# Two waits in front of one operation: the order in which they are written, in a recurrent loop

## The chip, the cores and the metric

The kernel runs on one core of a Trainium2 chip. The metric is the device time of one execution in microseconds. A core has engines that run side by side, each with its own instruction stream: PE (TensorE, matmuls; PEld is its loading of weights), DVE (VectorE), ACT (ScalarE), POOL (GpSimd) and SP (SyncE, which starts the DMAs here). They meet through semaphores: an operation raises one when it ends, and an operation elsewhere is held until the semaphore has reached a number.

## The reference, cut to what matters

Two layers follow each other on an input of 2 sequences, 1024 positions and 256 features. The first is a modulated linear map and a gated feed-forward net whose inputs and weights are rounded to a 4-bit grid in blocks of 16. The second is a recurrence over the positions and a feed-forward net of which each row uses one of 32 experts. The recurrence sets the time:

```python
def step(carry, xp_t):
    c, h = carry
    gates = xp_t + h @ Wr
    f, o, g = jnp.split(gates, 3, axis=-1)
    sf = jax.nn.sigmoid(f)
    c_new = c * sf + (1.0 - sf) * jnp.tanh(g)
    h_new = jax.nn.sigmoid(o) * jnp.tanh(c_new)
    return ((c_new, h_new), h_new)
_, hs = jax.lax.scan(step, (c0, h0), jnp.swapaxes(x_proj, 0, 1))
```

Each of the 1024 steps needs the `h` of the step before.

## The kernel before, in words

The positions are cut into 16 chunks of 64 (`CH` = 16, `STEPS` = 64). In a chunk's tile of 128 rows lie 64 positions of both sequences. While the loop runs the 64 recurrent steps of chunk c, the same engines also do, in small pieces written behind each step (`background`), the first layer of chunk c + 1 and the expert net of chunk c - 1 (and the rest of c - 2). No scheduler decides anything: each engine's stream is the order of the code, and the table of which piece stands at which step is in the code.

One step s of the recurrence, for the two halves m of the 256 features (`KD` = 2):

- PE, `recurrent`: 36 matmuls of 128 x 32 columns into the PSUM tile `gates` (line 334). The first 8 need the first half of the high part of `h` (semaphore `hi_ready`), the next 8 the second half, the next 8 the low part (`lo_ready`); with these the sums for f and g are complete (`gf_done`, once for each half). The last 12 make the sums for o (`o_done`).
- ACT, `gate_functions`: two sigmoids `fold` (line 609, one for each half, raising `gf_ready`), one sigmoid `so` (line 613, after `o_done`), two tanh `tc` (line 617, one for each half, after `c_ready`).
- DVE, `cell`: two scans that write `cells` (line 824, one for each half, raising `c_ready`), two products that write the high part of `h` (line 833, after `tc_ready`, raising `hi_ready`), the full product into `hist` (line 835, `h_ready`), a copy that keeps the new cell state in `fold` for the next step (line 837, raising `u_kept`), and the low part of `h` (line 840, `lo_ready`).

The step's input part is put into `gates` ahead of time, for 4 steps at once (`SEED` = 4): in a step that 4 divides, DVE copies the next four steps' f and g inputs (`seed_gf`, line 809, raising `gf_seeded`) behind its scans and the o inputs (`seed_o`, line 814) at its end; a chunk's first four steps are seeded two steps before the chunk begins.

So two operations of the loop have two waits. The first gate matmul of a step that 4 divides waits for `gf_seeded` and `hi_ready` (lines 340 and 343). The first scan of every step waits for `u_kept` and `gf_ready` (lines 820 and 822). A third, the low part of `h`, waits for `h_ready` and `hi_ready` (lines 838 and 839).

Line 391 is the last matmul of a piece of the expert net's first product (`first`): four matmuls at line 390 and this one; such a piece stands behind 16 steps of a chunk, the steps 24 to 31 among them. Line 399 is the expert net's second product, two matmuls here for each piece.

Of the kernel before, what the change touches and what calls it, by code (L numbers as in the profile page):

```python
# [26 lines left out]
def build(nc, x, xt, condt, w_mod, w_gu, w_down, wk, wr, router, router_b, w1, b1, w2, b2, out):  # L27
# [3 lines left out]
    STEPS = P // B  # L31
# [16 lines left out]
    SEED = 4  # L48

    with ExitStack() as ctx:  # L50
# [6 lines left out]
        def sem(name):  # L57
            return ctx.enter_context(nc.semaphore(name))
# [96 lines left out]
        gf_seeded, o_seeded = sem("gf_seeded"), sem("o_seeded")  # L155
# [3 lines left out]
        c_ready, u_kept, hi_ready, h_ready, lo_ready = (sem("c_ready"), sem("u_kept"), sem("hi_ready"), sem("h_ready"),  # L159
                                                        sem("lo_ready"))  # L160
# [93 lines left out]
        def _(pe):  # L254
# [73 lines left out]
            def recurrent(c, s):  # L328
                col = s % RING * BLOCK
                st = c * STEPS + s  # L330

                def pair(bk, lane, g, w, piece, m, k):
                    sums = gates[:, bk, col:col + BLOCK].rearrange("p (r q) -> p r q", q=LANE)
                    return pe.matmul(sums[:, :, lane * B:(lane + 1) * B],  # L334
                                     wr_h[:, w, k, g * D + m * P:g * D + (m + 1) * P],
                                     h16[:, s % 2, piece, k].unsqueeze(1).to_broadcast([P, REP, B]),
                                     start=False, stop=True, skip_group_check=True)

                if s % SEED == 0:
                    pe.wait_ge(gf_seeded, c * (STEPS // SEED) + s // SEED + 1)  # L340

                for k in range(KD):
                    pe.wait_ge(hi_ready, KD * st + k + 1)
                    for m in range(KD):
                        for w in (HIGH, LOW):
                            pair(m, 0, 2, w, HIGH, m, k)
                            pair(m, 1, 0, w, HIGH, m, k)

                pe.wait_ge(lo_ready, st + 1)
                for m in range(KD):  # L350
                    for k in range(KD):
                        pair(m, 0, 2, HIGH, LOW, m, k)
                        mm = pair(m, 1, 0, HIGH, LOW, m, k)
                    mm.then_inc(gf_done, 1)


                if st == 0:
                    pe.wait_ge(o_seeded, 1)
                elif s % SEED == 1 and s + SEED - 1 < STEPS:
                    pe.wait_ge(o_seeded, c * (STEPS // SEED) + s // SEED + 2)  # L360
                elif s == STEPS - 1 and c + 1 < CH:
                    pe.wait_ge(o_seeded, (c + 1) * (STEPS // SEED) + 1)
                for a, w in PARTS:
                    for m in range(KD):
                        for k in range(KD):
                            mm = pair(2, m, 1, w, a, m, k)
                mm.then_inc(o_done, 1)
# [155 lines left out]
            for c in range(CH):  # L523
                if c == 1:
                    pe.wait_ge(in_small, 64)
                    pe.wait_ge(in_w1, 16)
                    pe.wait_ge(in_w2, 16)
                for s in range(STEPS):
                    recurrent(c, s)
                    background(c, s)  # L530
            m = CH - 1
# [173 lines left out]
        def _(v):  # L705
# [101 lines left out]
            def seed_gf(s):  # L807
                at = s % RING * BLOCK
                v.tensor_copy(gates[:, :KD, at:at + SEED * BLOCK].rearrange("p m (a r) -> p m a r", r=BLOCK)[:, :, :, :3 * B],  # L809
                              xp_gf[:, :, s:s + SEED]).then_inc(gf_seeded, 1)  # L810

            def seed_o(s):
                at = s % RING * BLOCK
                v.tensor_copy(gates[:, 2, at:at + SEED * BLOCK].rearrange("p (a r) -> p a r", r=BLOCK)[:, :, :W],  # L814
                              xp_o[:, s:s + SEED]).then_inc(o_seeded, 1)

            def cell(c, s):
                st = c * STEPS + s
                ahead = s + SEED if s % SEED == 0 and s + SEED < STEPS else 0 if s == STEPS - 2 and c + 1 < CH else None
                v.wait_ge(u_kept, st + 1)  # L820
                for m in range(KD):
                    v.wait_ge(gf_ready, KD * st + m + 1)
                    half = fold[:, m * B:(m + 1) * B].rearrange("p b i q -> p (b i) q")
                    v.tensor_tensor_scan(cells[:, m * B:(m + 1) * B].rearrange("p b i -> p (b i)"), half[:, :, 0], half[:, :, 1],  # L824
                                         0.0, ALU.subtract, ALU.mult).then_inc(c_ready, 1)
                if ahead is not None:
                    if ahead == 0:
                        v.wait_ge(xp_ready, 3 * (c + 2))
                    seed_gf(ahead)
                nxt = h16[:, (s + 1) % 2]  # L830
                for m in range(KD):
                    v.wait_ge(tc_ready, KD * st + m + 1)
                    v.scalar_tensor_tensor(nxt[:, HIGH, m], so[:, m], H_SCALE, tc[:, m], ALU.mult, ALU.mult).then_inc(hi_ready, 1)  # L833
                h = hist[:, c % 2, :, s::STEPS]
                v.scalar_tensor_tensor(h, so[:], H_SCALE, tc[:], ALU.mult, ALU.mult).then_inc(h_ready, 1)  # L835
                v.wait_ge(c_ready, KD * (st + 1))
                v.tensor_copy(fold[:, :, 1, 0], cells[:, :, NODE - 2]).then_inc(u_kept, 1)  # L837
                v.wait_ge(h_ready, st + 1)
                v.wait_ge(hi_ready, KD * (st + 2))
                v.tensor_tensor(nxt[:, LOW], h, nxt[:, HIGH], ALU.subtract).then_inc(lo_ready, 1)  # L840
                if ahead is not None:
                    seed_o(ahead)
# [109 lines left out]
            for c in range(CH):  # L952
                for s in range(STEPS):
                    cell(c, s)
                    background(c, s)
# [47 lines left out]
```

## Time and profile before

| | us |
|---|---|
| median of 3 runs | 1852.89 (1851.87 to 1852.92) |
| the profiled execution | 1850.74 |
| its span, first to last instruction | 1848.7 |
| PE busy | 1679.1 (91%) |
| DVE busy | 1107.1 (60%) |
| ACT busy | 836.5 (45%) |
| mean granted TensorE clock | 0.958 of full speed |

The first 84 us prepare the weights and the first chunk; the recurrent loop runs from 83.8 to 1816.0 us; the rest is the last chunk's expert net. The starts of PE's instructions are recorded, the ends of its matmuls are modelled. The profile also shows instructions of the sequencer of an engine, in which the engine itself does nothing; a DVE or PE name with a q behind it is such a row.

### The profile page before, as it was taken

How to read it: one execution, taken by the hardware profiler on the slowest of the kernel's cores; microseconds unless marked ns; L12 is line 12 of the kernel's file. 1: busy time of each engine (PE TensorE's matmuls, PEld its weight loads, DVE VectorE, ACT ScalarE, POOL GpSimd, SP SyncE). 2: the span in 40 equal slices, each digit the busy share in tenths (PEclk: the TensorE clock that was granted, in tenths of full speed). 3: DMA queues.
4: the chain of work that ended last, by engine and by line, in shares of the span. 5: the costliest groups of instructions: out<-in, count | busy, mean ns of one | idle time of the engine just before them, and what ended most of it. 6: DMA issues, size and time to landing. Idle time of an engine off the chain costs nothing.

```text
span 1848.7 us, 96765 instructions
## 1 busy us (share of the span) xinstructions
PE 1679.1 (91%) x40057; PEld 1373.9 (74%) x40057; DVE 1107.1 (60%) x8425; ACT 836.5 (45%) x5624; POOL 11.5 (1%) x12
## 2 busy tenths in 40 slices
PE   2578799999999999999999999999999999999898
PEld 1467687777778777777777777777777778777776
DVE  8665565656656565665656566565656666565441
ACT  1244445454444545444444544444454444545342
POOL 2000000000000000000000000000000000000000
PEclk9876699999999999999999999999999999999688
DMA  4000000000000000000000000000000000000000
GB/s 188 7 4 9 3 3 9 4 12 4 12 3 4 12 4 12 3 12 3 4 12 3 12 3 12 4 4 12 4 12 4 12 3 4 9 6 4 6 4 7
DMA packets 9560, 20.76 MB, mean 11 GB/s; under 512 B 1536, under 2 KB 7712, under 8 KB 8864
## 3 DMA queue, kind: packets, MB, share of 16 engines
q1 hardware_dynamic: 9120, 14.58, 2.3%
q8 instruction: 314, 5.14, 1.2%
q14 instruction: 126, 1.03, 0.2%
HBM read 12.48 MB, written 2.10 MB: 8 GB/s over the span
## 4 chain that ended last, share of the span: by engine, by line
PE 74%; ACT 11%; DVE 11%; issue 4%; DMA 0%; SPq 0%; DVEq 0%
PE gates L334 58%; DVE h L833 7%; ACT so L613 6%; ACT tc L617 5%; PE mm_b L390 4%; PE mm_a L390 2%; PE turn_a L390 2%; PE mm_b L391 1%; PE mm_b L323 1%; PE turn_b L399 1%; PE mm_c L290 1%; PE mm_a L290 1%; PE mm_a L391 1%; PE turn_b L381 1%; PE mm_a L323 1%
## 5 line engine op out<-in xcount | busy, mean ns | idle before, releaser
L334 PEld LDWEIGHTS gates<-h,wr_h 128*128 128x128 f16 x36864 | 1001.3, 96 | 372.1 <-DVE h L833 251.8
L334 PE MATMUL gates<-h,wr_h 128*128 128x32 f16 x36864 | 1096.0, 177 | 112.8 <-DVE h L833 64.1
L609 ACT ACTIVATE fold<-gates 128x6 f32<-128x6 f32 x2048 | 285.0, 178 | 785.0 <-PE gates L334 785.0
L824 DVE TENSOR_TENSOR_SCAN cells<-fold 128x10 f32<-128x10 f32 x2048 | 265.2, 171 | 516.1 <-ACT fold L609 509.3
L833 DVE SCALAR_TENSOR_TENSOR h<-so,tc 128x2 f16<-128x2 f32 x2048 | 260.8, 161 | 167.8 <-ACT tc L617 147.4
L617 ACT ACTIVATE tc<-cells 128x2 f32<-128x2 f32 x2048 | 306.6, 196 | 3.0 <-DVE cells L824 3.0
L613 ACT ACTIVATE so<-gates 128x4 f32<-128x4 f32 x1024 | 177.2, 173 | 126.5
L399 PE MATMUL turn_b<-w_s,hid 128*128 128x256 f32 x512 | 175.7, 430 | 0.0
L840 DVE TENSOR_TENSOR h<-hist,h 128x4 f16<-128x4 f32 x1024 | 165.9, 162 | 3.3 <-issue 3.3
L837 DVE COPY fold<-cells 128x4 f32<-128x4 f32 x1024 | 166.9, 163 | 0.0
L835 DVE SCALAR_TENSOR_TENSOR hist<-so,tc 128x4 f32<-128x4 f32 x1024 | 161.9, 158 | 0.0
L390 PE MATMUL mm_b<-hist,w_s 128*128 128x128 f32 x496 | 87.8, 301 | 0.0
L399 PEld LDWEIGHTS turn_b<-w_s,hid 128*128 128x128 f32 x512 | 80.0, 194 | 1.3
L309 PE MATMUL mm_c<-wdown_t,hq_t 128*128 128x256 f32 x192 | 67.2, 437 | 0.7 <-ACT hq_t L581 0.7
L390 PEld LDWEIGHTS mm_b<-hist,w_s 128*128 128x128 f32 x496 | 66.3, 194 | 0.5
L809 DVE COPY gates<-xp_gf 128x48 f32<-128x48 f32 x256 | 49.9, 195 | 5.4 <-ACT xp_gf L593 5.1
L290 PE MATMUL mm_a<-wgu_t,oq_t 128*128 128x256 f32 x128 | 47.0, 457 | 0.7 <-ACT wgu_t L555 0.7
L390 PE MATMUL mm_a<-hist,w_s 128*128 128x128 f32 x256 | 47.1, 309 | 0.0
L814 DVE COPY gates<-xp_o 128x16 f32<-128x16 f32 x256 | 43.5, 170 | 0.0
L290 PE MATMUL mm_b<-wgu_t,oq_t 128*128 128x256 f32 x128 | 43.4, 426 | 0.0
L390 PE MATMUL turn_a<-hist,w_s 128*128 128x128 f32 x240 | 41.4, 295 | 0.0
L629 ACT ACTIVATE hid<-mm_b,b_s 128x128 f32<-128x128 f32 x124 | 37.7, 354 | 4.3 <-PE mm_b L391 4.3
(144 smaller groups left out, 1003.5 us busy)
## 6 DMA issues: line engine op xcount, KB each, us to landing
w_s<-in_w SPq DMA_DIRECT2D x2, 2048.0 KB, 13.8
xt_s<-in_xt SPq DMA_DIRECT2D x16, 128.0 KB, 2.5
x_s<-in_x SPq DMA_DIRECT2D x16, 128.0 KB, 2.1
out<-y_s SPq DMA_DIRECT2D x16, 128.0 KB, 2.0
wq_s<-in_w_gu SPq DMA_DIRECT2D x3, 384.0 KB, 5.6
wr_s<-in_wr SPq DMA_DIRECT2D x1, 768.0 KB, 7.7
wk_s<-in_wk SPq DMA_DIRECT2D x1, 768.0 KB, 9.3
wq_s<-in_w_down SPq DMA_DIRECT2D x2, 352.0 KB, 8.1
```

Source lines behind the costliest of these rows:

```text
L290: mm = pe.matmul(bk[:, a0:a1], oq_t[:, k], wgu_t[:, k, n0 * P + a0:n0 * P + a1], start=(k == 0), stop=(k == KD - 1))
L334: return pe.matmul(sums[:, :, lane * B:(lane + 1) * B], wr_h[:, w, k, g * D + m * P:g * D + (m + 1) * P], h16[:, s % 2, piece, k].unsqueez ...
L390: pe.matmul(dst, w1_s[:, k, b0:b0 + P], hist[:, m % 2, k], start=(k == 0), stop=False)
L399: mm = pe.matmul(turn_b[:, :D], hid[:, q, j], w2_s[:, b0], start=False, stop=(b0 == NB - 1), skip_group_check=True)
L609: act.activation(fold[:, m * B:(m + 1) * B].rearrange("p b i q -> p b (i q)")[:, :, 4:7], gates[:, m, col:col + 3 * B].rearrange("p (q b) ...
L613: act.activation(so[:].rearrange("p k b -> p (k b)"), gates[:, 2, col:col + W], ACT.Sigmoid, scale=1.0 / GATE_SCALE).then_inc(o_ready, 1)
L617: act.activation(tc[:, m], cells[:, m * B:(m + 1) * B, NODE - 1], ACT.Tanh).then_inc(tc_ready, 1)
L824: v.tensor_tensor_scan(cells[:, m * B:(m + 1) * B].rearrange("p b i -> p (b i)"), half[:, :, 0], half[:, :, 1], 0.0, ALU.subtract, ALU.mul ...
L833: v.scalar_tensor_tensor(nxt[:, HIGH, m], so[:, m], H_SCALE, tc[:, m], ALU.mult, ALU.mult).then_inc(hi_ready, 1)
L835: v.scalar_tensor_tensor(h, so[:], H_SCALE, tc[:], ALU.mult, ALU.mult).then_inc(h_ready, 1)
L837: v.tensor_copy(fold[:, :, 1, 0], cells[:, :, NODE - 2]).then_inc(u_kept, 1)
L840: v.tensor_tensor(nxt[:, LOW], h, nxt[:, HIGH], ALU.subtract).then_inc(lo_ready, 1)
```

## The change

Only the order of two waits in the code changes, at two places. In `recurrent` the wait for `gf_seeded` now stands behind the first wait for `hi_ready` and in front of the same matmul. In `cell` the wait for `u_kept` now stands behind the first wait for `gf_ready` and in front of the same scan. No operation is added, removed or moved, and every operation waits for the same semaphores and numbers as before.

```diff
-                if s % SEED == 0:
-                    pe.wait_ge(gf_seeded, c * (STEPS // SEED) + s // SEED + 1)
-
                 for k in range(KD):
                     pe.wait_ge(hi_ready, KD * st + k + 1)
+                    if k == 0 and s % SEED == 0:
+                        pe.wait_ge(gf_seeded, c * (STEPS // SEED) + s // SEED + 1)
                     for m in range(KD):
                         for w in (HIGH, LOW):
                             pair(m, 0, 2, w, HIGH, m, k)
...
             def cell(c, s):
                 st = c * STEPS + s
                 ahead = s + SEED if s % SEED == 0 and s + SEED < STEPS else 0 if s == STEPS - 2 and c + 1 < CH else None
-                v.wait_ge(u_kept, st + 1)
                 for m in range(KD):
                     v.wait_ge(gf_ready, KD * st + m + 1)
+                    if m == 0:
+                        v.wait_ge(u_kept, st + 1)
                     half = fold[:, m * B:(m + 1) * B].rearrange("p b i q -> p (b i) q")
```

In the built program an operation holds one wait; a second one gets an instruction of its own in front of it, which the engine's sequencer handles. In the lists below, the names in brackets stand in the order in which the engine's stream meets them: the last is on the operation, the ones ahead of it on instructions of their own (`x2`, `x7` are rows that repeat).

PE's stream around the start of chunk 0's step 4, before:

```order
L334 MATMUL gates<-h,wr_h 128x16x2 [waits lo_ready]
L334 MATMUL gates<-h,wr_h 128x16x2 x19
L334 MATMUL gates<-h,wr_h 128x16x2 [waits hi_ready,gf_seeded]
L334 MATMUL gates<-h,wr_h 128x16x2 x7
L334 MATMUL gates<-h,wr_h 128x16x2 [waits hi_ready]
```

and now:

```order
L334 MATMUL gates<-h,wr_h 128x16x2 [waits lo_ready]
L334 MATMUL gates<-h,wr_h 128x16x2 x19
L334 MATMUL gates<-h,wr_h 128x16x2 [waits gf_seeded,hi_ready]
L334 MATMUL gates<-h,wr_h 128x16x2 x7
L334 MATMUL gates<-h,wr_h 128x16x2 [waits hi_ready]
```

The separate instruction now carries `gf_seeded`, and the matmul `hi_ready`, as the ninth matmul always did.

DVE's stream in chunk 0's step 0 (the scan has the name SCALAR_TENSOR_TENSOR here), before:

```order
L824 SCALAR_TENSOR_TENSOR cells<-fold 128x10 [waits gf_ready,u_kept]
L824 SCALAR_TENSOR_TENSOR cells<-fold 128x10 [waits gf_ready]
L809 COPY gates<-xp_gf 128x2x4x6
L833 SCALAR_TENSOR_TENSOR h<-so,tc 128x2 [waits tc_ready] x2
L835 SCALAR_TENSOR_TENSOR hist<-so,tc 128x4
L837 COPY fold<-cells 128x4 [waits c_ready]
L840 TENSOR_TENSOR h<-hist,h 128x4 [waits hi_ready,h_ready]
```

and now:

```order
L824 SCALAR_TENSOR_TENSOR cells<-fold 128x10 [waits u_kept,gf_ready]
L824 SCALAR_TENSOR_TENSOR cells<-fold 128x10 [waits gf_ready]
L808 COPY gates<-xp_gf 128x2x4x6
L833 SCALAR_TENSOR_TENSOR h<-so,tc 128x2 [waits tc_ready] x2
L835 SCALAR_TENSOR_TENSOR hist<-so,tc 128x4
L837 COPY fold<-cells 128x4 [waits c_ready]
L840 TENSOR_TENSOR h<-hist,h 128x4 [waits hi_ready,h_ready]
```

Only the first scan's two waits have changed places; the low part of `h` keeps its two.

## Rows read from the trace of the kernel before

**Rows 1.** The page: span, and shares of the chain that ended last.
```profile
span 1848.7 us, 96765 instructions
...
PE 74%; ACT 11%; DVE 11%; issue 4%; DMA 0%; SPq 0%; DVEq 0%
```
**Rows 2.** That chain in order of time: start us, us, what.
```profile
902.25 0.17 ACT so L613
902.42 0.13 ACT tc L617
...
902.58 0.17 DVE h L833
...
902.80 1.08 PE gates L334 x36
```
**Rows 3.** Timeline, an ordinary step: start us, us, engine, line, operation, idle before.
```profile
901.85 0.28 ACT L609 ACTIVATE fold<-gates 128x6 f32<-128x6 f32 x2 [0.59 <-PE gates L334]
...
902.06 0.68 PE L399 MATMUL turn_b<-w_s,hid 128*128 128x256 f32 x2
902.13 0.26 DVE L824 TENSOR_TENSOR_SCAN cells<-fold 128x10 f32<-128x10 f32 x2 [0.22 <-ACT fold L609]
902.25 0.17 ACT L613 ACTIVATE so<-gates 128x4 f32<-128x4 f32 x1
902.34 0.30 ACT L617 ACTIVATE tc<-cells 128x2 f32<-128x2 f32 x2
...
902.58 0.25 DVE L833 SCALAR_TENSOR_TENSOR h<-so,tc 128x2 f16<-128x2 f32 x2 [0.19 <-ACT tc L617]
...
902.79 0.96 PEld L334 LDWEIGHTS gates<-h,wr_h 128*128 128x128 f16 x36 [0.46 <-DVE h L833]
902.80 1.06 PE L334 MATMUL gates<-h,wr_h 128*128 128x32 f16 x36
```
**Rows 4.** Timeline, first and last of 255 boundaries into a fourth step.
```profile
90.17 0.25 DVE L833 SCALAR_TENSOR_TENSOR h<-so,tc 128x2 f16<-128x2 f32 x2 [0.19 <-ACT tc L617]
...
90.45 0.98 PEld L334 LDWEIGHTS gates<-h,wr_h 128*128 128x128 f16 x36 [0.75 <-issue]
90.48 1.05 PE L334 MATMUL gates<-h,wr_h 128*128 128x32 f16 x36 [0.68 <-DVE h L833]
...
1809.72 0.26 DVE L833 SCALAR_TENSOR_TENSOR h<-so,tc 128x2 f16<-128x2 f32 x2 [0.19 <-ACT tc L617]
...
1810.00 0.98 PEld L334 LDWEIGHTS gates<-h,wr_h 128*128 128x128 f16 x36 [0.52 <-issue]
1810.03 1.05 PE L334 MATMUL gates<-h,wr_h 128*128 128x32 f16 x36
```
**Rows 5.** Timeline, a boundary behind a matmul of line 391.
```profile
895.86 0.25 DVE L833 SCALAR_TENSOR_TENSOR h<-so,tc 128x2 f16<-128x2 f32 x2 [0.19 <-ACT tc L617]
...
895.97 0.23 PE L391 MATMUL mm_b<-oh_tb,spread 32*128 32x128 bf16 x1
...
896.12 0.96 PEld L334 LDWEIGHTS gates<-h,wr_h 128*128 128x128 f16 x36
```
**Rows 6.** Timeline, ACT in a step of the first chunk.
```profile
100.11 0.17 ACT L613 ACTIVATE so<-gates 128x4 f32<-128x4 f32 x1
100.18 0.29 ACT L617 ACTIVATE tc<-cells 128x2 f32<-128x2 f32 x2
```
**Rows 7.** Lines 343 and 822: sequencer's instructions, duration ns min/median/max, first and last start.
```profile
L343 PEldq EVENT_SEMAPHORE  x256: 51/51/3539, 80.2 to 1809.9; - x128
...
L822 DVEq EVENT_SEMAPHORE  x1024: 21/21/21, 84.7 to 1815.9; - x171
```
**Rows 8.** Groups by line: busy us, mean ns of one, idle before and what ended it.
```profile
L609 ACT ACTIVATE fold<-gates 128x6 f32<-128x6 f32 x2048 | 285.0, 178 | 785.0 <-PE gates L334 785.0
...
L833 DVE SCALAR_TENSOR_TENSOR h<-so,tc 128x2 f16<-128x2 f32 x2048 | 260.8, 161 | 167.8 <-ACT tc L617 147.4
```
**Rows 9.** Stretches of the first chunk and of a middle one: busy us, PEclk, DMA.
```profile
83.80:194.10 110.30, 88.28 (x2382) 75.89 (x2383) 64.46 (x515) 46.34 (x332) 0.00 (x0) 0.71 0.02 6
...
951.90:1059.70 107.80, 102.65 (x2501) 83.78 (x2502) 65.96 (x523) 51.54 (x351) 0.00 (x0) 1.00 0.03 7
```

## The prediction

> **What bounds the kernel now.** I read the page first: the profiled execution took 1850.74 us, its span is 1848.7 us, and PE stands on 74% of the chain that ended last, ACT and DVE on 11% each [rows 1]. PE's busy share alone says little, since a matmul's end is modelled and its starts here are only 25 ns apart. So I read the chain in order of time next, inside the loop. There it goes round in a circle: the gate matmuls of a step, `so`, `tc`, `h`, and the gate matmuls of the next step [rows 2]. The loop has 1024 such steps, about 1.68 us each (107.80 us for the 64 steps of one chunk [rows 9]). The background matmuls run in the hole between two steps' gate matmuls, and mostly end before `h` does.
>
> The chain puts `so` ahead of `tc` because ACT takes its work in order and was busy with `so` until `tc` began. Whether `so` or the scan really held `tc` it can't tell. The timeline of one ordinary step [rows 3] gives the other path: the `fold` pair starts at 901.85, one `fold` takes 178 ns [rows 8], so the first ends at 902.03; the first scan starts at 902.13, 0.10 us later. For comparison, `h` starts about 33 ns after the end of the `tc` it waits for, in the median of the 1024 steps. Both are hand-overs from ACT to DVE. What differs is how the wait is carried: at line 822 the sequencer holds an instruction of its own for the wait, 1024 times, and at line 343 another 256 times [rows 7]. Line 822 is the wait for `gf_ready`, line 343 the one for `hi_ready`: the second-written wait gets the separate instruction, the first-written one stays on the operation. In this kernel the separate one is, both times, the wait that ends last. `tc`, `h` and the gate matmuls of the other steps carry their only wait themselves.
>
> **Part one: PE, the steps that s divides by 4.** In an ordinary step `h`'s first half starts at 902.58, lasts 161 ns [rows 8], and the first gate weights load at 902.79: 0.05 us [rows 3]. Over the 588 ordinary step boundaries without the bias matmul of line 391 in front, the starts in the trace give 52 to 54 ns, and 58 ns to the first matmul (median). In a step with the separate wait, `h` starts at 90.17 and ends at 90.33, the weights load at 90.45 and the first matmul starts at 90.48; the last such step reads 1809.72, 1810.00 and 1810.03 [rows 4]. Over all 255 such boundaries: 116 ns to the weights, 147 ns to the matmul. The sequencer's instruction of 51 ns [rows 7] lies in that gap, starting about 40 ns after `h` ends.
>
> After the change the separate instruction waits for `gf_seeded`, which the DVE raised four steps earlier (two for a chunk's first step), and the matmul waits for `hi_ready` like in the other steps. I price it at what those show: 147 − 58 = 89 ns less. Against it goes 14 ns: the 36 gate matmuls of such a step take 1.05 us, of an ordinary one 1.06 (1051 and 1065 ns in the medians) [rows 3, 4], because in a step that starts late the first weights are in before the first matmul is let through. Net 75 ns. What covers the separate instruction afterwards is the hole in front of `h`: the background matmuls of the ordinary step start from 902.06 [rows 3], the last of them a median 0.43 us before the gate weights load over such steps, so the sequencer has passed it by then. If that cover were gone it would cost its 51 ns again.
>
> 60 of the 255 boundaries lie behind a line 391 matmul (steps 27, 31, 39, 59 of most chunks, by the code). There PE is late itself: in the ordinary ones the matmul of line 391 starts at 895.97 and the gate weights load at 896.12, 0.15 us later, while `h` had ended at 896.02 [rows 5]; `h` to weights is 99 ns (median) and to matmul 104. So these gain 147 − 104 − 14 = 29 ns.
> 195 × 75 ns = 14.6 us; 60 × 29 ns = 1.7 us; part one 16.3 us.
>
> **Part two: DVE, the first scan of every step.** The separate instruction now waits for `u_kept`, which the copy of the step before raised some 0.79 us before the scan starts, and the scan carries `gf_ready` itself. By `tc` to `h` (33 ns) the scan should start 101 − 33 = 68 ns sooner. DVE is free for it: the operation before the scan has ended before the first `fold` in all but 16 steps. The copy, the scan and everything behind them keep their order.
> What is late next? `tc` starts 34 ns after the first scan's end in nearly every step, the shortest hand-over that I find, so the scan holds it and not `so`; `tc` starts 0.09 us after `so` does [rows 3]. In 69 steps, most of them in the first two chunks, `tc` starts only 0.07 us (70 ns) after `so` [rows 6], and 38 to 40 ns after the scan: the gate matmuls run slower there, `so` comes later, and now ACT's own order holds `tc`. So 70 ns is as close as ACT follows `so` with `tc`. Of the 68 ns of the scan only 91.5 − 70 = 21.5 ns (mean) reach `tc`, and through it `h` and PE. The second `tc` follows the first by 111 ns and its scan has room.
> The bounds are 0 (ACT gives nothing, the nearest row being the usual 0.09) and 68 ns; a loss has no place here, because no instruction is added or moved past another; I take 21.5, since a row of this engine and this very pair shows it.
> It reaches the end in the steps where `h` holds PE: 195 + 588 = 783, less the 69 that are at 70 ns already: 714 × 21.5 ns = 15.4 us. Behind line 391 PE has 45 ns of lateness (99 − 54), and nothing comes through.
>
> The rule on such pairs. The row shows `so` at 173 ns, `tc` starting 70 ns into it at best [rows 6]. The Trainium skill (ScalarE: Activation LUTs, What ACT_TABLE_LOAD costs) says that back-to-back ACTIVATEs overlap by about 93 ns; that speaks against a part of this gain, since `tc` could then start no sooner than 173 − 93 = 80 ns after `so`. By it part two would be an estimated 8 us. The trace's 69 steps overlap by 103 ns, so I go by the row, and keep the rule as a rival.
>
> **Sum.** 16.3 + 15.4 = 31.7 us off 1850.7 is 1819.0 us for the profiled execution. The median of the runs is 1852.9, 2.2 us above it, so 1821 us.
>
> **Rivals.**
> *ACT's order gives less.* If `tc` can't follow `so` sooner than it does in most steps, part two is nothing: 1852.9 − 16.3 = 1837 us. For it speaks that the chain names `so` [rows 2]; against it, the 70 ns steps.
> *An overlap of 93 ns at most.* `tc` 80 ns behind `so` gives 714 × 11.5 = 8.2 us, 1828 us in all. Against it stand 69 steps.
> *PE keeps its cost.* If the separate instruction on PE delays the matmul behind it whichever wait it carries, only part two is left: 1852.9 − 15.4 = 1837 us. The 51 ns of the instruction speak for it, the hole of 0.43 us against.
> *Nothing moves.* If the chip's hand-over is the same for either order, and the 0.10 and 0.12 us have another cause (the scan's operation, the seeding): 1853 us. Against it: scan and `h` are slow at the same two places at which line 822 and line 343 stand.
> *Slower: PE's clock.* The granted clock is 1.00 in most chunks, 0.71 in the first, whose 64 steps take 110.30 us against 107.80 [rows 9], 39 ns per step more, with less background work. If the new rhythm let the clock fall to that in the other 14 chunks that now run at or near full speed, 896 × 39 ns = 35 us would eat the gain: 1852.9 − 31.7 + 35 = 1856 us; it decides from about 813 of these steps on. For it speaks only that the clock does fall in this loop; against it, that it falls where PE has least to do, and the change takes idle time out.
>
> **How the numbers follow.** Forecast 0.66, ACT's order 0.11, the overlap rule 0.08, PE keeps its cost 0.05, nothing 0.05, slower 0.05. About 0.2% is what a measurement of this kernel tells from no change. So faster 0.90, same 0.05, slower 0.05. The forecast's own range is about 1816 to 1827 (a floor on ACT a few ns off, 60 boundaries that give nothing or all). The range for 8 in 10 takes in the half gains: 1813 to 1838.
>
> **What would show it.** In the changed kernel's trace: `h` end to first gate weights 0.05 us in steps that 4 divides, with their 36 matmuls at 1.06 us instead of 1.05; first `fold` end to first scan 0.03 to 0.04 us in every step; `tc` 0.07 us behind `so`, and the scan ended well before it; a chunk in mid-loop at about 105.8 us instead of 107.7. It would be wrong if `tc` stayed 0.09 behind `so` with the scan early, if the weights of the fourth steps still loaded 0.1 us after `h`, or if the granted clock of the middle chunks fell.

## The result, and the profile after

The changed kernel takes 1809.28 us (median of 4 runs, 1808.44 to 1812.43) against 1852.38 before: ratio 0.977, interval 0.975 to 0.979. That is 43 us less, where 31.7 were forecast, and below the range. Run once more, beside other runs of before, it took 1808.47 against 1850.74: ratio 0.977, interval 0.975 to 0.978. The direction was right; the gain was larger, and two steps of the sum were too small.

The page of the changed kernel, its span and the chain that ended last (shares by engine):

```profile
span 1810.5 us, 96765 instructions
...
PE 90%; DVE 5%; ACT 3%; issue 2%; DMA 0%; SPq 0%; DVEq 0%
```

PE had 74% of that chain in [rows 1]; now the chain stays on PE and its background work more often, and goes over ACT and DVE less. That does not show that PE now bounds the loop: the ends of its matmuls are modelled, and by the starts the gate weights still load 54 ns after `h` in the median of the 783 boundaries that `h` held before. The timeline of the step that [rows 3] shows (start us, us, engine, line, operation; ACT's line numbers are one lower now):

```profile
885.57 0.28 ACT L608 ACTIVATE fold<-gates 128x6 f32<-128x6 f32 x2 [0.59 <-PE gates L334]
...
885.78 0.28 DVE L824 TENSOR_TENSOR_SCAN cells<-fold 128x10 f32<-128x10 f32 x2 [0.15 <-ACT fold L608]
...
885.97 0.17 ACT L612 ACTIVATE so<-gates 128x4 f32<-128x4 f32 x1
886.04 0.29 ACT L616 ACTIVATE tc<-cells 128x2 f32<-128x2 f32 x2
...
886.27 0.26 DVE L833 SCALAR_TENSOR_TENSOR h<-so,tc 128x2 f16<-128x2 f32 x2 [0.21 <-ACT tc L616]
...
886.49 0.96 PEld L334 LDWEIGHTS gates<-h,wr_h 128*128 128x128 f16 x36 [0.43 <-DVE h L833]
```

The first `fold` ends at 885.57 + 0.18 = 885.75, and the scan starts at 885.78: 0.03 us, not 0.10. `tc` starts 0.07 us behind `so`, not 0.09. From `so`'s start to `h`'s start it is 0.30 us; before it was 902.58 − 902.25 = 0.33. That stretch holds the larger of the forecast's two errors.

A fourth step, the first of the 255 that [rows 4] shows, now:

```profile
94.69 0.26 DVE L833 SCALAR_TENSOR_TENSOR h<-so,tc 128x2 f16<-128x2 f32 x2 [0.21 <-ACT tc L616]
...
94.91 0.97 PEld L334 LDWEIGHTS gates<-h,wr_h 128*128 128x128 f16 x36 [0.65 <-DVE h L833]
94.91 1.06 PE L334 MATMUL gates<-h,wr_h 128*128 128x32 f16 x36 [0.55 <-DVE h L833]
```

`h` ends at 94.85 and the weights load at 94.91: 54 ns in the median of these steps, where 116 had been. The 36 matmuls take 1.06 us as in every step, not 1.05. The separate instructions are all still there, and last as long as in [rows 7] (duration ns min/median/max, first and last start):

```profile
L342 PEldq EVENT_SEMAPHORE  x256: 51/51/51, 87.9 to 1770.8; - x128
...
L822 DVEq EVENT_SEMAPHORE  x1024: 21/21/21, 87.7 to 1777.0; - x171
```

They now hold waits that are long over when an instruction reaches them. The middle chunk of [rows 9] (start to start of its first gate matmul) takes 105.21 us at a granted clock of 1.00, against 107.80 (columns: stretch, length, busy us of PE, PEld, DVE, ACT, POOL, then PEclk and DMA):

```profile
934.08:1039.29 105.21, 102.49 (x2502) 83.50 (x2502) 67.32 (x524) 49.66 (x352) 0.00 (x0) 1.00 0.03 7
```

### The profile page after: what moved, and what is told of

Its sections match the earlier page's. It is cut to its first block, busy times and chain, and to the rows that moved or that the text cites. A ratio compares the mean times of both kernels' runs of the same rounds, so it can differ in the third digit from the quotient of the medians.

```text
span 1810.5 us, 96765 instructions
## 1 busy us (share of the span) xinstructions
PE 1678.8 (93%) x40057; PEld 1371.3 (76%) x40057; DVE 1128.8 (62%) x8425; ACT 807.6 (45%) x5624; POOL 11.5 (1%) x12
## 4 chain that ended last, share of the span: by engine, by line
PE 90%; DVE 5%; ACT 3%; issue 2%; DMA 0%; SPq 0%; DVEq 0%
PE gates L334 59%; PE turn_b L398 8%; PE mm_b L389 4%; PE mm_c L309 3%; PE mm_a L389 2%; PE mm_a L290 2%; PE turn_a L389 2%; PE mm_b L290 2%; DVE h L833 2%; ACT so L612 2%; PE mm_c L290 1%; PE mm_b L390 1%; PE mm_a L323 1%; PE mm_b L323 1%; PE mm_c L323 1%
## 5 line engine op out<-in xcount | busy, mean ns | idle before, releaser
L824 DVE TENSOR_TENSOR_SCAN cells<-fold 128x10 f32<-128x10 f32 x2048 | 285.8, 179 | 432.2 <-ACT fold L608 425.6
L616 ACT ACTIVATE tc<-cells 128x2 f32<-128x2 f32 x2048 | 297.0, 196 | 0.0
L389 PE MATMUL turn_a<-hist,w_s 128*128 128x128 f32 x240 | 41.4, 295 | 0.0
```

The lines of the kernel that those rows point to most:

```text
L389: pe.matmul(dst, w1_s[:, k, b0:b0 + P], hist[:, m % 2, k], start=(k == 0), stop=False)
L616: act.activation(tc[:, m], cells[:, m * B:(m + 1) * B, NODE - 1], ACT.Tanh).then_inc(tc_ready, 1)
```

## The experiments

The first four kernels ran on one chip, beside runs of the kernel before with a median of 1850.74 us.

**One half each.** `pe_only` keeps before's `cell`:

```diff
-                if s % SEED == 0:
-                    pe.wait_ge(gf_seeded, c * (STEPS // SEED) + s // SEED + 1)
                 for k in range(KD):
                     pe.wait_ge(hi_ready, KD * st + k + 1)
+                    if k == 0 and s % SEED == 0:
+                        pe.wait_ge(gf_seeded, c * (STEPS // SEED) + s // SEED + 1)
```

> The kernel before with the PE half of the change alone (the first gate matmul of every fourth step carries hi_ready itself). My theory: the separate instruction costs only where it holds the wait that ends last. So the fourth steps' first gate weights load 54 ns after h ends instead of 116, their 36 matmuls take 1065 ns instead of 1051, DVE and ACT stay as before (first scan 101 ns after the first fold's end, tc 92 ns after so and 204 ns long, five scans 450 ns late): 195 x 75 ns + 60 x 29 ns = 16.3 us less, 1836 us. Rival (the change's two halves only work together, since either half leaves a separate wait on the loop's circle): under 5 us. Rival (a fourth step is slow for another reason, the seeding): 0 us.

Measured: 1835.36 us, ratio 0.991 (0.990 to 0.993), 15.4 us less. Weights 53 ns after `h` in the fourth steps, 36 matmuls 1065 ns, `tc` and the five late scans as before. The term of part one stands.

`dve_only` keeps before's `recurrent`:

```diff
-                v.wait_ge(u_kept, st + 1)
                 for m in range(KD):
                     v.wait_ge(gf_ready, KD * st + m + 1)
+                    if m == 0:
+                        v.wait_ge(u_kept, st + 1)
```

> The kernel before with the DVE half alone (the first scan of every step carries gf_ready itself). My theory now, with tc sized by its end: so's start to the first tc's end falls from 296 to 267 ns, 29 ns in 714 steps = 20.7 us, and no scan is late at a block of the instruction stream (5 x 0.35 us = 1.75 us): 22.5 us less, 1830 us. The forecast's sizing by tc's start (21.5 ns): 15.4 us, 1837 us. The overlap of 93 ns: 8 us, 1844 us. The fourth steps' gate weights still load 116 ns after h.

Measured: 1823.98 us, ratio 0.985 (0.983 to 0.986), 26.8 us less. 15.4 and 26.8 make 42.2, what both halves give together; neither needs the other. `so`'s start to the first `tc`'s end is 266 ns, no scan is late. Of the 4.3 us above my 22.5, 1.8 lie in the 60 boundaries behind line 391, where PE still has its separate instruction, so that `h` holds them (30 ns each), and the rest, as far as the runs resolve it, in late operations that I had not counted yet (below). The boundary into the fourth step that follows the step shown above:

```profile
894.25 0.17 ACT L613 ACTIVATE so<-gates 128x4 f32<-128x4 f32 x1
894.32 0.29 ACT L617 ACTIVATE tc<-cells 128x2 f32<-128x2 f32 x2
894.55 0.25 DVE L834 SCALAR_TENSOR_TENSOR h<-so,tc 128x2 f16<-128x2 f32 x2 [0.21 <-ACT tc L617]
...
894.82 0.15 PEld L334 LDWEIGHTS gates<-h,wr_h 128*128 128x128 f16 x3 [0.49 <-issue]
```

`tc` follows `so` by 0.07, and PE still loads 0.11 us after `h` (894.55 + 0.16): one half is done, the other isn't.

**Scatter.** `after_again` is the changed kernel, unedited.

> The changed kernel once more, for the share that is scatter: its first profiled execution spent 88.0 us ahead of the loop, the one of before 83.8, with the granted clock at 0.86 and 0.92 in that stretch. If that is scatter of the clock, this profile's stretch is within 83 to 89 us and the loop itself takes 1688 to 1690 us again; if it belongs to the change, it is 88 again. Time 1808 to 1812 us.

Measured: 1808.47 us; 85.2 us ahead of the loop, 1688.6 us in it (1689.8 in the first profile, 1732.2 before). So most of the 4 us that the first profile lost ahead of the loop belong to that execution, not to the change.

**The cost in every step.** `pe_every` writes the wait for `gf_seeded` first in all 1024 steps:

```diff
+                pe.wait_ge(gf_seeded, c * (STEPS // SEED) + s // SEED + 1)
+
                 for k in range(KD):
                     pe.wait_ge(hi_ready, KD * st + k + 1)
-                    if k == 0 and s % SEED == 0:
-                        pe.wait_ge(gf_seeded, c * (STEPS // SEED) + s // SEED + 1)
```

> The changed kernel with the gf_seeded wait written first in every step, so that a separate instruction holds hi_ready in all 1024 steps (the seeds are where they were). My theory: every step pays what the fourth ones paid before, 75 ns in the 783 boundaries that h holds, about nothing behind line 391 where PE is 70 ns late itself: 58.7 us more than the changed kernel, 1868 us; first gate weights 116 ns after h in all steps. Rival (the seeding made the fourth steps slow): the changed kernel's 1809 us, or at most 16 us more.

Measured: 1866.94 us, 58.5 us over the changed kernel of the same runs. An ordinary step now looks as a fourth one did:

```profile
910.94 0.26 DVE L833 SCALAR_TENSOR_TENSOR h<-so,tc 128x2 f16<-128x2 f32 x2 [0.21 <-ACT tc L616]
...
911.22 0.85 PEld L334 LDWEIGHTS gates<-h,wr_h 128*128 128x128 f16 x31 [0.49 <-issue]
```

0.12 us from `h`'s first end to the weights. So it is the place of the wait, not the seeding, and 75 ns is its price (58.5 us over 783 boundaries).

`scan2`, `low_swap`, `low_one` and `no_sep` ran on another chip, beside a kernel before of 1852.53 us; I compare ratios. `shift1` ran once, for its trace.

**The same cost off the circle.** `scan2` gives the second scan a separate instruction that holds its `gf_ready`:

```diff
                 for m in range(KD):
+                    if m == 1:
+                        v.wait_ge(u_kept, st + 1)
                     v.wait_ge(gf_ready, KD * st + m + 1)
                     if m == 0:
                         v.wait_ge(u_kept, st + 1)
```

> The changed kernel, but with the u_kept wait also written first for the second scan of each step, so that a separate instruction holds gf_ready for it: the same cost put in the same stream, beside the circle. My theory (such an instruction costs 68 ns to the operation behind it, and the end of the program only what is left of that after the slack): the second scan starts 101 ns after the second fold ends instead of 33; in the changed kernel the second tc starts 76 ns after that scan's end and needs 34, so tc moves by about 26 ns, the second h with it, and PE, which has 180 ns from there and needs 54, does not notice. Time 1809 us (within 3 us: code blocks may stall again at the second scan, 9 x 0.2 us). Rival (each late separate wait costs the end its 68 ns, or at least the 26 ns of tc): 20 to 50 us more, 1829 to 1859 us.

Measured: 1813.89 us, ratio 0.979 (0.978 to 0.981), some 4 us over the changed kernel, and above the 1812 that I had allowed. The second scan starts 101 ns after its `fold`, the second `tc` 122 ns behind the first (94 in the changed kernel) and 34 after the scan: as worked out. Most of it is lost in the slack, as my theory had it, but not all: eight second scans are late by some 350 ns, and in the median the 18th gate matmul follows the 17th, which waits for the low part of `h`, after 27 ns, not 25.

**The mistake at the third place.** `low_swap`:

```diff
-                v.wait_ge(h_ready, st + 1)
                 v.wait_ge(hi_ready, KD * (st + 2))
+                v.wait_ge(h_ready, st + 1)
                 v.tensor_tensor(nxt[:, LOW], h, nxt[:, HIGH], ALU.subtract).then_inc(lo_ready, 1)
```

> The changed kernel with the two waits of the low part of h swapped, so that the separate instruction holds h_ready, which ends last, and the operation hi_ready: the change's mistake made at the third place. My theory: the low part starts about 101 ns after hist ends instead of 35, 66 ns later; its end to the 17th gate matmul is 107 ns now and can't be under about 54 to 58, so the 17th matmul and everything behind it come 13 to 17 ns later in the 783 boundaries that h holds: 10 to 13 us more, 1819 to 1822 us; behind line 391 nothing. Rival (the low part has slack, as the profile names no wait for it): 1809 us.

Measured: 1835.07 us, ratio 0.990 (0.989 to 0.992): some 25 us over the changed kernel, twice my number.

```profile
896.05 0.16 DVE L835 SCALAR_TENSOR_TENSOR hist<-so,tc 128x4 f32<-128x4 f32 x1
896.09 1.00 PEld L334 LDWEIGHTS gates<-h,wr_h 128*128 128x128 f16 x36 [0.43 <-DVE h L833]
896.09 1.10 PE L334 MATMUL gates<-h,wr_h 128*128 128x32 f16 x36
896.12 0.16 DVE L837 COPY fold<-cells 128x4 f32<-128x4 f32 x1
896.31 0.16 DVE L840 TENSOR_TENSOR h<-hist,h 128x4 f16<-128x4 f32 x1
```

The low part starts at 896.31, 0.10 us after `hist`'s end; the 36 matmuls take 1.10 us. The 17th starts 22 ns late, near my 13 to 17. But the next one follows it by 39 ns, not 25 as in a run without a break: PE pays another 14 ns to start again. 36 ns x 783 = 28 us. I had left that restart out.

**The operations that are late by 0.3 us.** Five first scans of before start 450 ns after their `fold`, not 101. One of them, in chunk 12, before (timeline, the same columns):

```profile
1470.06 0.28 ACT L609 ACTIVATE fold<-gates 128x6 f32<-128x6 f32 x2 [0.42 <-PE gates L334]
...
1470.46 0.17 ACT L613 ACTIVATE so<-gates 128x4 f32<-128x4 f32 x1
1470.69 0.26 DVE L824 TENSOR_TENSOR_SCAN cells<-fold 128x10 f32<-128x10 f32 x2 [1.09 <-ACT fold L609]
...
1470.91 0.30 ACT L617 ACTIVATE tc<-cells 128x2 f32<-128x2 f32 x2 [0.27 <-DVE cells L824]
```

and after:

```profile
1440.07 0.28 ACT L608 ACTIVATE fold<-gates 128x6 f32<-128x6 f32 x2 [0.34 <-PE gates L334]
...
1440.28 0.28 DVE L824 TENSOR_TENSOR_SCAN cells<-fold 128x10 f32<-128x10 f32 x2 [0.61 <-ACT fold L608]
...
1440.54 0.29 ACT L616 ACTIVATE tc<-cells 128x2 f32<-128x2 f32 x2
```

Nine second scans of before are late by 290 ns, and eleven low parts by some 346. Counted through DVE's stream from 1, each of the 25 has a number that leaves 64 on division by 128, and no other first scan, second scan or low part has. All stand directly behind a separate instruction or one place on. `shift1` puts one empty instruction ahead of the loop in the kernel before:

```diff
             clear = linked(v.memset(fold[:], 0.0))
+            v.engine_nop()
```

> The kernel before with one empty instruction put on DVE ahead of the loop, so that every later DVE instruction moves on by one number. My theory of the late operations (first of a block of 128 behind a separate wait that ends late; in the kernel before all 25 of them have a number that leaves 64 on division by 128): the five late scans move from the steps (chunk, step) (5,12), (7,46), (12,52), (14,0), (14,49) to the nine (1,17), (2,28), (2,40), (2,53), (4,1), (5,24), (5,36), (8,8), (11,16), 350 ns late; the late low parts from eleven to the five (0,55), (6,60), (10,54), (12,2), (12,14). Rival (late for what they compute, or for a transfer that passes at that time): the same steps as before, or other ones. The time tells nothing here (one look, under 2 us of difference).

Measured: the nine named scans are late, by 351 to 370 ns, the five named low parts by 345 to 364, and no others of the two kinds. Six second scans, of which the expectation says nothing, are late by 290 ns as well, and have such a number too. Chunk 1, step 17, where before's first scan was in time (first DVE, then ACT):

```profile
226.28 0.26 DVE L824 TENSOR_TENSOR_SCAN cells<-fold 128x10 f32<-128x10 f32 x2 [0.93 <-ACT fold L609]
...
225.65 0.28 ACT L609 ACTIVATE fold<-gates 128x6 f32<-128x6 f32 x2 [0.19 <-PE gates L334]
```

`fold` ends at 225.83, the scan starts at 226.28. So the place in the stream decides, not the work.

`low_one` takes the separate instruction away from the low part:

```diff
                 v.wait_ge(h_ready, st + 1)
-                v.wait_ge(hi_ready, KD * (st + 2))
```

> The changed kernel with the low part of h waiting for h_ready alone (hist comes behind both high parts on the same engine, so it tells of them too). My theory of the late operations: DVE's instructions come in blocks of 128, and an operation that is first in a block behind a separate wait starts 290 to 350 ns late, since the sequencer gets to the block only after that wait has ended. In the changed kernel 11 low parts are late in that way (+342 to +362 ns), and no scan. Without the separate instruction there is none: 11 x about 0.27 us = 3 us less, 1806 us, no low part late. Rival (the late starts have to do with the operation or the data, not with the wait): 11 late ones again, 1809 us.

Measured: 1803.93 us, ratio 0.974 (0.972 to 0.975), some 5 us under the changed kernel where 3 were expected, the loop 4.0 us shorter than in its second profile. No first scan, second scan or low part is late. The low part of chunk 3, step 26, in the changed kernel:

```profile
451.48 0.16 DVE L835 SCALAR_TENSOR_TENSOR hist<-so,tc 128x4 f32<-128x4 f32 x1
451.55 0.17 DVE L837 COPY fold<-cells 128x4 f32<-128x4 f32 x1
452.02 0.16 DVE L840 TENSOR_TENSOR h<-hist,h 128x4 f16<-128x4 f32 x1 [0.30 <-issue]
```

and in this one:

```profile
447.64 0.16 DVE L835 SCALAR_TENSOR_TENSOR hist<-so,tc 128x4 f32<-128x4 f32 x1
447.71 0.16 DVE L837 COPY fold<-cells 128x4 f32<-128x4 f32 x1
447.83 0.16 DVE L839 TENSOR_TENSOR h<-hist,h 128x4 f16<-128x4 f32 x1
```

0.47 us from the copy's start to the low part's, and 0.12.

`no_sep` also leaves out the `u_kept` and `gf_seeded` waits but for the first step:

```diff
                     pe.wait_ge(hi_ready, KD * st + k + 1)
-                    if k == 0 and s % SEED == 0:
-                        pe.wait_ge(gf_seeded, c * (STEPS // SEED) + s // SEED + 1)
+                    if k == 0 and st == 0:
+                        pe.wait_ge(gf_seeded, 1)
...
                     v.wait_ge(gf_ready, KD * st + m + 1)
-                    if m == 0:
-                        v.wait_ge(u_kept, st + 1)
+                    if st == 0 and m == 0:
+                        v.wait_ge(u_kept, 1)
```

> As the kernel before this one, and the u_kept and gf_seeded waits are left out but for the first step, since gf_ready and hi_ready are raised later in the same chain of work and tell of them too: no separate instruction is left in front of the loop's scans, low parts and gate matmuls. My theory: a separate instruction whose wait ended long ago costs nothing, so this is as fast as the kernel with the low part's one wait, 1806 us, within 1 us. Rival (a separate instruction costs its 21 or 51 ns wherever it stands): 1024 x 21 ns on DVE and 256 x 51 ns on PE, up to 20 to 30 us less, 1776 to 1786 us.

Measured: 1802.71 us, ratio 0.973 (0.972 to 0.975). Its interval and the one above overlap nearly whole: a separate instruction whose wait is long over costs nothing that shows here. Both kernels beat before and the changed one.

## Why the prediction was wrong

What bounds the kernel, and the mechanism, were right: two places, a separate instruction that held the late wait, 0.10 to 0.12 us where 0.03 to 0.05 do. The rivals fell: ACT's order gave the 70 ns in all 1024 steps; PE kept no cost; both halves moved; the clock of the middle chunk stayed at 1.00.

*Part one, 16.3 us: right.* Alone it gave 15.4 us, 53 to 54 ns to the weights, 1065 ns for the 36 matmuls. Behind line 391 PE holds the boundary as worked out: the weights load 128 ns after the end of the now earlier `h`.

*Part two, 15.4 us: the first step that failed.* "Only 91.5 − 70 = 21.5 ns (mean) reach `tc`" is right for `tc`'s start, but `h` waits for its end. A `tc` that follows `so` after 70 ns takes 197 ns, one that follows after 92 takes 204. From `so`'s start to the first `tc`'s end it was 296 ns and is 267: 29 ns, and 714 x 29 = 20.7 us. With that in place of 15.4 the sum would have come to 1816 us, still above what was measured. The row was there: in [rows 6] the pair of `tc` takes 0.29 us and in [rows 3] 0.30, and before's 69 steps have a median of 270 ns from `so`'s start to `tc`'s end. Why the recorded `tc` is shorter is open.

*What the sum put at nothing: the second step that failed.* It passed over the late operations: in before, the five first scans, the second scans and two `h` behind a late seed stretch their steps and the next ones. Against the first profile of after, its repeat and `dve_only` alike, these steps shrink by about 4.4 us more than others of their kind. The trace of before showed the late scans, and the prediction took medians.

Put together: 16.3 + 20.7 + 4.4 = 41.4 us, against 42.4 and 43.6 us by which the loop is shorter in the two profiles of the changed kernel. The rest, 1.0 to 2.2 us, is not resolved: the median step differs by 2 ns between those two profiles, which is 2 us over the loop.

*The overlap rule.* `tc` overlaps `so` by 102 to 106 ns in every step now (`so`'s 173 or 174 ns, less 70). By that row the 93 ns of the Trainium skill (ScalarE: Activation LUTs, What ACT_TABLE_LOAD costs) is no limit in this kernel, and the measurement decides.

## What to carry to other kernels

Where an operation has two waits, look for which of them gets an instruction of its own, and let that be the one that is long over: on the circle of a loop the wrong order cost 60 to 90 ns at each hand-over here, of which 75 ns (PE) and 29 ns (DVE) reached the step, 2.3% of the kernel in all. Size a hand-over by the end that the next engine waits for, not by a start. And look at the outliers of a hand-over as well as its median: what repeats at the same steps has a cause that can be found.

## What the runs showed of the hardware

DVE's stream has places, 128 instructions apart, at which the next instruction is late by 0.29 to 0.37 us if the sequencer has been held just in front of it (25 of 25 late scans and low parts in before stand there, 14 of 14 named ahead in `shift1`, none is late in `low_one`). The transfers that load the instructions are in the trace too. The page of before has two queues of that kind (packets, MB, share of 16 engines):

```profile
q8 instruction: 314, 5.14, 1.2%
q14 instruction: 126, 1.03, 0.2%
```

Those of queue 14 move 8192 bytes each, and DVE and ACT together have 16184 instructions in the trace, 126 times 128. At all 81 such places of DVE's stream in the loop of before, one starts 0.24 to 0.97 us after the instruction there. In `no_sep`, where no wait of the loop's scans and low parts holds the sequencer, one starts 0.9 to 3.5 us ahead of it at 62 of the loop's 65 places. So code is loaded in blocks of 128, and earlier where the sequencer can run ahead. But none of the 25 late operations has a transfer of queue 14 between the end of its wait and its start: they do not wait for a load that is under way, and what the 0.35 us go on stays open.

The Trainium skill (Advanced Engine Details and Errata, ISA Cache) has lines of 256 instructions, configurable for each engine. PE fits that (queue 8's 314 transfers of 16384 bytes, for 80488 instructions of PE); for DVE these runs say 128.

A gate matmul that has to wait in the middle of a run costs PE 14 ns beyond the wait (39 instead of 25 ns to the next, in `low_swap`).
